# Second feed-forward: B and C in one product, one decay matrix for both directions of the scan, the state's factor as the scale of the exponential

**Profiler page.** How to read it: one execution, slowest core, us unless ns; L and a number is a source line. 1 busy time by engine, 2 the same in 40 slices (tenths; PEclk the granted TensorE clock), 3 DMA queues, 4 the chain that set the end, 5 groups by cost and what they waited for, 6 DMA issues and landing times. The chain is left out here.

```text
span 3595.0 us, 68386 instructions
## 1 busy us (share of the span) xinstructions
PE 2780.8 (77%) x19338; PEld 2159.6 (60%) x19338; DVE 2294.9 (64%) x6663; ACT 1709.0 (48%) x4840; POOL 940.4 (26%) x908
## 2 busy tenths in 40 slices
PE   4999984991876906699999998688885777739993
PEld 2666654991766906366766666455652544429993
DVE  4666653666674674677777776488884677734555
ACT  1333332663663626344444443466662555515664
POOL 0222334662342415011111111000001133332442
PEclk9999996996887958799999999799997888959997
DMA  5111102334221214000000000000001000002225
GB/s 175 48 53 53 53 31 57 83 84 155 86 61 53 63 56 153 4 1 1 0 0 0 0 0 1 26 19 24 18 18 54 9 23 18 24 29 57 64 61 164
DMA packets 142548, 168.56 MB, mean 47 GB/s; under 512 B 19920, under 2 KB 118224, under 8 KB 141776
## 3 DMA queue, kind: packets, MB, share of 16 engines
q1 hardware_dynamic: 117744, 120.77, 11.2%
q0 software_dynamic: 21504, 44.74, 3.5%
q10 hardware_dynamic: 3168, 1.49, 0.2%
HBM read 115.87 MB, written 51.05 MB: 46 GB/s over the span
## 5 line engine op out<-in xcount | busy, mean ns | idle before, releaser
L1084 POOL DMA_INDIRECT y_rows<-ffn_e_rows_out,ffn_e_scatter_at x352 | 340.1, 966 | 437.0 <-DVE ffn_e_rows_out L1112 253.6
L1225 PE MATMUL bank<-ffn_e_xT,ffn_e_mine 128*128 128x128 f32 x3360 | 438.7, 278 | 2.1 <-ACT ffn_e_xT L1158 1.4
L1225 PEld LDWEIGHTS bank<-ffn_e_xT,ffn_e_mine 128*128 128x128 f32 x3360 | 409.4, 195 | 3.4 <-ACT ffn_e_xT L1158 2.2
L828 POOL DMA_INDIRECT sorted_rows<-ffn_r_h,ffn_r_slot x320 | 317.2, 991 | 318.6 <-issue 318.3
L1160 ACT ACTIVATE ffn_e_mine<-constants 128x512 f32 (+1 forms) x352 | 250.2, 712 | 125.9 <-issue 71.3
L1235 PE MATMUL bank<-ffn_e_mine,ffn_e_hid 128*128 128x128 f32 x1968 | 278.1, 276 | 3.0 <-DVE ffn_e_hid L1136 2.5
L1132 DVE TENSOR_TENSOR ffn_e_hid<-ffn_e_act,bank 128x256 f32<-128x256 f32 (+1 forms) x280 | 136.1, 486 | 223.5 <-ACT ffn_e_act L1185 172.9
L1235 PEld LDWEIGHTS bank<-ffn_e_mine,ffn_e_hid 128*128 128x128 f32 x1968 | 247.5, 192 | 6.0 <-DVE ffn_e_hid L1136 5.6
L2408 ACT ACTIVATE gnn_prob<-bank,gnn_low 128x256 f32<-128x256 f32 x512 | 193.9, 490 | 51.6 <-DVE gnn_low L2326 51.6
L2326 DVE TENSOR_REDUCE gnn_low<-bank 128x2 f32<-128x512 f32 x256 | 159.0, 684 | 60.7 <-PE bank L2502 60.3
L819 POOL TENSOR_TENSOR ffn_r_rstd<-ffn_r_var,minus_half 128x4 f32<-128x4 f32 x48 | 49.8, 1038 | 501.5 <-DVE ffn_r_var L707 358.7
(11 more groups left out here) (483 smaller groups left out, 6760.7 us busy)
## 6 DMA issues: line engine op xcount, KB each, us to landing
g_adj<-in_adjT SPq DMA_DIRECT2D x48, 512.0 KB, 4.0
ffn_e_rows_in<-sorted_rows SPq DMA_DIRECT2D x346, 66.0 KB
ffn_c_y<-y_rows SPq DMA_DIRECT2D x80, 256.0 KB, 3.2
g_adj_rows<-in_adj SPq DMA_DIRECT2D x16, 512.0 KB, 4.6
gnn_adj<-in_adjT SPq DMA_DIRECT2D x16, 512.0 KB, 3.9
constants<-in_ffn SPq DMA_DIRECT2D x1, 6281.0 KB, 18.1
y_rows<-ffn_e_rows_out,ffn_e_scatter_at POOLq DMA_INDIRECT x352, 2.2
constants<-in_ffn SPq DMA_DIRECT2D x1, 5206.0 KB, 15.2
```

The costliest lines, as they stand in the source:

```text
L828: g.indirect_dma_start(self.c.sorted_rows, bass.IndirectOffsetOnAxis(self.slot[par][:, k, j:j + 1], 0), self.h[par][:, j, :], None).then_i ...
L1084: g.indirect_dma_start(c.y_rows, bass.IndirectOffsetOnAxis(scatter_at[par][:, k:k + 1], 0), rows_out[par][:, k, :], None).then_inc(scatter ...
L1225: ins = pe.matmul(chunk(part, ch), chunk(weights[:, i * HALF:(i + 1) * HALF], ch), x, start=True, stop=True)
```

**Starting point.**

- median of three runs: 3596.44 us (3595.86 to 3598.4)
- the profiled execution: its own time, and its span: 3596.79 us, 3595.0 us
- busy in the span: PE, DVE, ACT, POOL: 77%, 64%, 48%, 26%
- the 48 us from 1794 to 1842 (one turn of `ffn2`): PE, DVE, ACT, POOL busy: 44.46, 34.56, 21.73, 8.60 us
- the same: granted TensorE clock: 0.96

**Reference program.**

```python
def _hydra(u, in_w, conv_w, conv_b, dt_bias, A_log, Dp, fcD_w, norm_w, out_w):
    zxbcdt = u @ in_w.T                       # z 512, x 512, B 64, C 64, dt 8 + 8
    ...
    dt = softplus(dt + dt_bias)               # a forward and a flipped copy
    xBC = silu(causal conv of 3 taps over x, B, C)
    ...
    dA = jnp.exp(dt * -jnp.exp(A_log))        # A_log: one value for each of 8 heads
    dBx = jnp.einsum('blh,bln,blhp->blhpn', dt, B2, x2)
    def step(h, inp):
        dA_t, dBx_t, C_t = inp
        h = h * dA_t[:, :, None, None] + dBx_t
        return (h, jnp.einsum('bhpn,bn->bhp', h, C_t))
    ...                                       # scan over 64 tokens, both directions
    y = y_fw shifted by one + y_bw shifted by one
    y = y + x_og * jnp.repeat(x_og @ fcD_w.T + Dp, P, axis=-1)
    yg = y * silu(z)
    yg = yg * rsqrt(mean(yg ** 2) + 1e-05) * norm_w
    return yg @ out_w.T
```

**Modification.**

`conv_bc` is now laid out on 128 partitions, B on the lower 64 and C on the upper 64. B and C come from one product of four steps instead of two of four, and their convolution and tanh run once on 128 partitions. GpSimd masks `dt` itself (`dt_run`), and the factor `-exp(A_log)` of a head is given to ScalarE as the scale of the exponential, which now runs head by head. GpSimd adds the two masked copies of `dt` (`dt_both`), VectorE adds the two masked triangles of B·C (`g_both`), and GpSimd multiplies both into `factor`. VectorE makes one decay matrix for each head, `exp * factor`, and TensorE multiplies it with `xtok`, which no longer has to be multiplied with `dt`.

```diff
 # GpSimd
                     for d in range(2):
                         g.wait_ge(dt_ready, t + 1)
-                        g.tensor_tensor(a_run[d][:], per_head(am[...], P), masks[:, d, None, :]..., ALU.mult).then_inc(a_run_ready, 1)
-                    for d in range(2):
-                        g.wait_ge(xtok_ready, t + 1)
-                        g.tensor_tensor(heads(xdt[d][:]), heads(xtok[:]), per_head(dt[...], HD2), ALU.mult).then_inc(xdt_ready, 1)
+                        g.tensor_tensor(dt_run[d][:], per_head(dt[...], P), masks[:, d, None, :]..., ALU.mult).then_inc(dt_run_ready, 1)
+                    g.wait_ge(dt_run_ready, t * 2 + 2)
+                    g.tensor_tensor(dt_both[:], dt_run[0][:], dt_run[1][:], ALU.add).then_inc(dt_both_ready, 1)
+                    g.wait_ge(dt_both_ready, now)
+                    for half in range(2):
+                        part = slice(half * 4, half * 4 + 4)
+                        g.wait_ge(g_both_ready, t + 1)
+                        g.tensor_tensor(factor[:, part, :], dt_both[:, part, :], g_both[:, None, :]..., ALU.mult).then_inc(factor_ready, 1)
+                    g.wait_ge(xtok_ready, t + 1)
                     g.wait_ge(g8_ready, t + 1)
                     g.tensor_tensor(heads(term[:]), heads(xtok[:]), per_head(g8[:], HD2), ALU.mult).then_inc(term_ready, 1)
 # VectorE
-                    then(v, v.scalar_tensor_tensor(dt[:], u[:], 0.0, s[:], ALU.max, ALU.add), sp, n + 14)
-                    v.tensor_tensor(am[:], dt[:], neg_a[:], ALU.mult).then_inc(dt_ready, 1)
-                    then(v, tap_last(bcpad, conv_bc, w["convb_bc"], bc, range(2)), conv, t * 4 + 3)
-                    then(v, tap_more(1, bcpad, conv_bc, bc, range(2)), conv, t * 4 + 4)
-                    tap_more(0, bcpad, conv_bc, bc, range(2)).then_inc(bc_ready, 1)
+                    v.scalar_tensor_tensor(dt[:], u[:], 0.0, s[:], ALU.max, ALU.add).then_inc(dt_ready, 1)
+                    then(v, tap_last(bcpad, conv_bc, w["convb_bc"], bc, range(1)), conv, t * 4 + 3)
+                    then(v, tap_more(1, bcpad, conv_bc, bc, range(1)), conv, t * 4 + 4)
+                    tap_more(0, bcpad, conv_bc, bc, range(1)).then_inc(bc_ready, 1)
...
                     v.wait_ge(gm_ready, t + 1)
+                    v.tensor_tensor(g_both[:], gm[:, 0, :], gm[:, 1, :], ALU.add).then_inc(g_both_ready, 1)
                     for half in range(2):
                         v.wait_ge(D_exp, t * 2 + half + 1)
-                        for d in range(2):
-                            v.tensor_tensor(decay[2 * d + half][:], B[6 + half][:]..., gm[:, d, None, :]..., ALU.mult).then_inc(decay_ready, 1)
+                        v.wait_ge(factor_ready, t * 2 + half + 1)
+                        v.tensor_tensor(decay[half], B[6 + half][:]..., factor[:, half * 4:half * 4 + 4, :], ALU.mult).then_inc(decay_ready, 1)
 # ScalarE
-                        a.activation(B[6 + half][:], B[6 + half][:], ACT.Exp).then_inc(D_exp, 1)
+                        for k in range(4):
+                            one = B[6 + half][:, k * P:(k + 1) * P]
+                            ins = a.activation(one, one, ACT.Exp, scale=neg_a[:, half * 4 + k:half * 4 + k + 1])
+                        ins.then_inc(D_exp, 1)
 # TensorE
-                    for j in range(2):
-                        for k in range(KC):
-                            ins = mm(B[6][0:NS2, j * P:(j + 1) * P], in_w[:, k, 2 * IN2 + j * NS2:2 * IN2 + (j + 1) * NS2], tokens(stT[:, k]), ...)
+                    for k in range(KC):
+                        ins = mm(B[6][:, 0:P], in_w[:, k, 2 * IN2:2 * IN2 + 2 * NS2], tokens(stT[:, k]), start=(k == 0), stop=(k == KC - 1))
...
-                    pe.wait_ge(decay_ready, t * 4 + 4)
-                    pe.wait_ge(xdt_ready, t * 2 + 2)
+                    pe.wait_ge(xtok_ready, t + 1)
                     for hd in range(HEADS2):
-                        for d in range(2):
-                            ins = mm(B[5][...], decay[2 * d + hd // 4][:, hd % 4, :], xdt[d][...], start=(d == 0), stop=(d == 1))
+                        if hd % 4 == 0:
+                            pe.wait_ge(decay_ready, t * 2 + hd // 4 + 1)
+                        ins = mm(B[5][...], decay[hd // 4][:, hd % 4, :], xtok[...], start=True, stop=True)
```

More of the change, by code:

```diff
@@ L1709 @@
     w_fx=(P, IN2), b_fx=(P, IN2), w_x=(P, IN2), b_x=(P, KC), w_slice=(P, P), b_slice=(P, IN2), temp=(P, HEADS2),
-    in_w=(P, KC * PROJ2), conv_x=(P, KC * TAPS2), convb_x=(P, KC), conv_bc=(NS2, 2 * TAPS2), convb_bc=(NS2, 2),
+    in_w=(P, KC * PROJ2), conv_x=(P, KC * TAPS2), convb_x=(P, KC), conv_bc=(P, TAPS2), convb_bc=(P, 1),
     dt_bias=(P, 2 * HEADS2), a_log=(P, 2 * HEADS2), skip=(P, HEADS2), fcd=(P, KC * HEADS2), norm_w=(P, IN2),
@@ L1720, in phase_ffn2 @@
     conv_x = w["conv_x"].rearrange("p (k n) -> p k n", k=KC)
-    conv_bc = w["conv_bc"].rearrange("p (k n) -> p k n", k=2)
+    conv_bc = w["conv_bc"][:, None, :]
     hy_out = w["hy_out"].rearrange("p (k n) -> p k n", k=KC)
@@ L1758, in phase_ffn2 @@
         xT = sb("xT", [P, KC, P])
-        bcpad, bc, tbc = sb("bcpad", [NS2, 2, 2, TAPS2 - 1 + SL]), sb("bc", [NS2, 2, 2, SL]), sb("tbc", [NS2, 2 * P])
+        bcpad, bc, tbc = sb("bcpad", [P, 1, 2, TAPS2 - 1 + SL]), sb("bc", [P, 1, 2, SL]), sb("tbc", [P, P])
         Bt, Cpad = sb("Bt", [NS2, P]), sb("Cpad", [NS2, P + 2])
-        dtr, u, m, e, e2, r, s, s2, poly, dt, am = (sb(n, [P, 2 * HEADS2]) for n in (
-            "dtr", "u", "m", "e", "e2", "r", "s", "s2", "poly", "dt", "am"))
-        gm = sb("gm", [P, 2, P])
+        dtr, u, m, e, e2, r, s, s2, poly, dt = (sb(n, [P, 2 * HEADS2]) for n in (
+            "dtr", "u", "m", "e", "e2", "r", "s", "s2", "poly", "dt"))
+        gm, g_both = sb("gm", [P, 2, P]), sb("g_both", [P, P])
         xtok = sb("xtok", [P, IN2])
-        xdt = [sb(f"xdt{i}", [P, IN2]) for i in range(2)]
-        a_run = [sb(f"a_run{i}", [P, HEADS2, P]) for i in range(2)]
-        decay = [c.spare["ffn2"][:, q * 4 * P:(q + 1) * 4 * P].rearrange("p (h t) -> p h t", h=4) for q in range(4)]
+        dt_run = [sb(f"dt_run{i}", [P, HEADS2, P]) for i in range(2)]
+        dt_both, factor = sb("dt_both", [P, HEADS2, P]), sb("factor", [P, HEADS2, P])
+        decay = [c.spare["ffn2"][:, q * 4 * P:(q + 1) * 4 * P].rearrange("p (h t) -> p h t", h=4) for q in range(2)]
         g8, term, yg, yn = sb("g8", [P, HEADS2]), sb("term", [P, IN2]), sb("yg", [P, IN2]), sb("yn", [P, IN2])
@@ L1775, in phase_ffn2 @@
          xc_ready, bc_ready, tx_ready, tbc_ready, xT_ready, bct_ready, sp, spm_ready, spe_ready, dt_ready, G_ps,
-         gm_ready, xt_ps, xtok_ready, g8_ready, term_ready, a_run_ready, xdt_ready, D_ps, D_exp,
+         gm_ready, g_both_ready, xt_ps, xtok_ready, g8_ready, term_ready, dt_run_ready, dt_both_ready, factor_ready, D_ps, D_exp,
          decay_ready, y_ps, y_sum, yg_ready, ms_ready, ve_ready, rstd_ready, yn_ready, yT_ps, ygT_ready, ot_ps,
@@ L1781, in phase_ffn2 @@
              "xc_ready bc_ready tx_ready tbc_ready xT_ready bct_ready sp spm_ready spe_ready dt_ready G_ps "
-             "gm_ready xt_ps xtok_ready g8_ready term_ready a_run_ready xdt_ready D_ps D_exp "
+             "gm_ready g_both_ready xt_ps xtok_ready g8_ready term_ready dt_run_ready dt_both_ready factor_ready D_ps D_exp "
              "decay_ready y_ps y_sum yg_ready ms_ready ve_ready rstd_ready yn_ready yT_ps ygT_ready ot_ps "
@@ L1797, in turn @@
                         g.wait_ge(dt_ready, t + 1)
-                        g.tensor_tensor(a_run[d][:], per_head(am[:, d * HEADS2:(d + 1) * HEADS2], P),
-                                        masks[:, d, None, :].broadcast_to([P, HEADS2, P]), ALU.mult).then_inc(a_run_ready, 1)
-                    for d in range(2):
-                        g.wait_ge(xtok_ready, t + 1)
-                        g.tensor_tensor(heads(xdt[d][:]), heads(xtok[:]), per_head(dt[:, d * HEADS2:(d + 1) * HEADS2], HD2),
-                                        ALU.mult).then_inc(xdt_ready, 1)
+                        g.tensor_tensor(dt_run[d][:], per_head(dt[:, d * HEADS2:(d + 1) * HEADS2], P),
+                                        masks[:, d, None, :].broadcast_to([P, HEADS2, P]), ALU.mult).then_inc(dt_run_ready, 1)
+                    g.wait_ge(dt_run_ready, t * 2 + 2)
[4 more added lines that the diff above has]
+                        g.wait_ge(g_both_ready, t + 1)
+                        g.tensor_tensor(factor[:, part, :], dt_both[:, part, :], g_both[:, None, :].broadcast_to([P, 4, P]),
+                                        ALU.mult).then_inc(factor_ready, 1)
+                    g.wait_ge(xtok_ready, t + 1)
                     g.wait_ge(g8_ready, t + 1)
@@ L1916, in turn @@
                         soft_b(t + 1, 1 - par, 1)
-                    n = t * 14
+                    n = t * 13
                     v.wait_ge(xpad_ready, t + 1)
@@ L1946, in turn @@
                     v.wait_ge(bc_ready, t + 1)
```

(39 more changed lines are left out.)

**Predicted.** It took most of a turn as bound by TensorE, but the scan by a chain through VectorE, GpSimd and ScalarE. Its terms summed to +0.4 to +0.5 us a turn, +7 us over 16 turns: 3604 us, range 3578 to 3632.

**Effect.** Change in run time: +1.3%.

| | before | after |
|---|---|---|
| median | 3597.52 us (3589.09 to 3604.12, 8 runs beside the changed kernel) | 3641.86 us (3636.35 to 3652.12, 7 runs) |
| ratio to before | 1 | 1.0127, 95% interval 1.0111 to 1.0142 |
| span of the profiled execution | 3595.0 us | 3642.9 us |
| length of a turn of `ffn2`, median | 47.85 us | 51.11 us |
| of it at the half TensorE clock, median | 3.4 us | 10.2 us |

The change made the kernel about 44 us slower. The prediction had the direction, with 3604 us, but the time lies outside its range of 3578 to 3632 us. The length of a turn is taken from the start of one first masking pass of GpSimd to the next. From the first to the last turn it took 715.1 us before and 763.0 us after, 47.9 us more, which is the whole growth of the span.

What follows compares the result with a forecast made beforehand.

Steps and rivals of the forecast that it cites:

- VectorE's SBUF-only steps stand still while GpSimd works, so a third GpSimd pass makes xT end 0.4 us later: In the scan, `dt_both` was to run about 1.9 us until about 1801.8, so xT ends near 1802.2 instead of 1801.8.
- the other terms: Second exponentials, 1.2 instead of 0.58 us, and the decays behind them, 0.69 us instead of 2 x 0.687, were to cancel.
- The strongest way to end faster: xT slips in ahead of `dt_both`: In the scan, the chain from B·C on would then start about 1 us earlier, giving a time of about 3580 us.
- B, C and dt come about 0.5 us earlier: At the scan's start, one VectorE step and half of a product fewer were to bring these about 0.5 us earlier.
- The exponentials in four steps cost 0.6 us, the halved decays give it back: In the scan's second half, exponentials take 1.2 instead of 0.58 us, decays 0.69 us instead of 2 x 0.687; these cancel.
- The y products' saving turns into waiting: The y product falls from 3.75 to about 1.9 us, but TensorE then waits for ScalarE's copy of swT.
- A second drop of the clock as an upward risk, 1.6 us a turn, 25 us in all, caused by the shorter y: Ahead of the pooling products, a second thin stretch could bring 3 us at half clock, costing about 1.6 us a turn.

Runs made afterwards that it cites:

- the last fills: The changed kernel with `dt_both` held back until B and C are ready and TensorE's waits filled with unread products; 3556.31 us, ratio to before 0.9882.

**Why the prediction was right in direction and too small in size.**

**The main cause.** The new GpSimd pass `dt_both` (128x1024, both operands in SBUF) runs exactly when VectorE comes to Bt, the step that finishes B. Bt reads two SBUF tensors, takes 0.28 us when undisturbed and stands on the path to the B·C products. It now takes 2.43 us. TensorE idles for 1.84 us in front of the B·C products, and its half-clock time in a turn grows from 3.4 to 10.2 us. Both together make a turn 51.1 instead of 47.9 us, 16 times. This is shown: with `dt_both` only held back until B and C were ready, all else as changed, the kernel took 3594.2 us instead of 3641.9 us, the time of before (0.9990 of it, interval 0.9976 to 1.0003).

**How much is the hold, and how much the clock.** Four kernels were run: `dt_both` in its place or held back, and TensorE's waits empty or filled with products that nothing reads. Median lengths of a turn:

| | waits empty | waits filled |
|---|---|---|
| `dt_both` beside Bt | 51.1 us, 10.2 at half clock | 47.3 us, none |
| `dt_both` held back | 47.8 us, 6.8 at half clock | 45.3 us, none |

At full clock the hold costs 47.3 - 45.3 = 2.0 us a turn, which is Bt's 2.43 - 0.28 = 2.15 us almost whole. With the waits empty it costs 3.3 us, and brings 3.4 us more of half clock along. The two filled kernels do not have the same fills: with `dt_both` beside Bt there are 768 columns before the wait for B and C and 1280 behind the y products, with it held back 1536 behind the y products alone; so the 2.0 us are good to a few tenths at best.

**Step by step.**

- *VectorE's SBUF-only steps stand still while GpSimd works, so a third GpSimd pass makes xT end 0.4 us later; with the other terms cancelling, that is the whole sum, +0.4 to +0.5 us a turn.* This is the step that failed. The mechanism was right, but the sum had the wrong step held, too small a delay, and nothing at all for TensorE's clock, which stood beside it as a risk only. xT is not held (0.68 us); the step behind it, Bt, is, for 2.15 us. Counted from silu(z), C is ready after 17.35 us instead of 16.43, which is 0.9 us later and not 0.4. The turn as a whole grew by 3.3 us, with 6.8 us more of it at half clock. `dt_both` was put at 1.9 us, like the masking passes, and took 2.88 us in its place and 2.35 us away from it; the difference fits a wait for xT, which had started just ahead of it. The working was also inconsistent: with GpSimd busy until 1801.8 us and xT's 0.68 us behind it, xT would end near 1802.5 us, 0.7 us later. And of the four steps in 2.79 us that it read as held, only the first was (1.88 us); the other three took 0.34 us each, after the pass had ended. The Trainium skill, "SBUF — State Buffer", section "SBUF: two separate sides", describes an exclusive lock between a VectorE step that has two SBUF inputs, or runs in a mode with two ports, and a GpSimd instruction that reads SBUF: whichever of the two starts first has the shared ports for the whole instruction. The traces agree: Bt, with two SBUF inputs, ended 0.14 us behind `dt_both`; xT, which got in first, ran at full speed; and steps that read one SBUF tensor, X, took their usual 0.28 to 0.30 us in the middle of the pass.
- *The strongest way to end faster: xT slips in ahead of `dt_both`.* xT did slip in, and the time did not fall. One short step's escape says nothing while another short step follows it on the same path. The order hardly matters for that second step: xT and `dt_both` together took 2.89 us with xT first, and by their lengths alone (0.68 + 2.35, an estimate) would take 3.0 us the other way round; Bt comes behind both either way.
- *B, C and dt come about 0.5 us earlier.* Right: the stretch from silu(z) to the first masking pass fell from 10.6 to 10.1 us. With the B and C part of the change alone in the kernel before, C was ready 0.75 us sooner after the first masking pass, and the whole took 3599.3 us, no less than before: more half clock came with it.
- *The exponentials in four steps cost 0.6 us, the halved decays give it back.* The instructions behaved so: the four steps, which last 0.34 us each and overlap, took 1.11 us instead of 0.58 us, and a half's decays fell from 1.29 to 0.69 us.
- *The y products' saving turns into waiting.* Right: TensorE's wait for ScalarE's copy of swT grew from 0.82 to 3.12 us, and with the y products issued twice it fell to 1.34 us and the kernel took 3642.9 us, the same.
- *A second drop of the clock as an upward risk, 1.6 us a turn, 25 us in all, caused by the shorter y.* The drop came, at the pooling products, but its weight and its cause were wrong. In weight, the clock's part was not a risk beside the sum but larger than the whole sum: filling the waits with products that nothing reads gave 3.8 us a turn back, more than the 3.3 us by which the turn had grown, and the half-clock stretch that was there before, over the scan's products, had doubled as well, from 3.4 to 6.8 us. In cause, doubling the y products left both stretches of half clock as they were, while moving `dt_both` took 3.4 us of half clock away.

**Why the change brought no gain even without the hold.** With `dt_both` held back the sum of y comes 2.5 us sooner after the first masking pass than before (15.3 instead of 17.8 us). Behind it TensorE waits 3.8 us for ScalarE, whose softmax pieces did not get shorter, and then runs the dense pooling products at half clock, 5.72 us for the eight instead of 3.67 us. The turn ends after 47.8 us, as before. Filling that wait, and the two short ones in front of the exponents, made it 45.3 us and the kernel 3556.3 us, 1.2% under before. How much of these 1.2% the fills would have given the kernel before, which has 3.4 us at half clock in most turns, was not measured; so it stays open how much of the gain belongs to the change.

The half clock after thin stretches fits what the Trainium skill, "TensorE: Matmul & The Clock Gate", section "Part 1: The HAM clock gate", states: the clock is halved or full by how busy TensorE has been recently. The traces here show both levels, 0.50 and 1.00, and the full one all through the median turn once the waits were filled.

**What to carry to other kernels.**

When work moves to GpSimd, look which VectorE steps that read two SBUF tensors will run beside it, all of them in their order and not the first only: a step of 0.28 us can take as long as the GpSimd pass, and one wait that starts the pass a little later can give everything back (here 48 us). Where TensorE's clock falls in thin stretches, price a delay or a saved product together with the stretch behind it: a saving that turns into a TensorE wait can come back as half clock on the next dense products. Whether the clock is what limits is quickly told by filling the waits with products that nothing reads.

**What the runs showed of the hardware.**

- A VectorE step that reads two SBUF tensors and comes to a GpSimd pass already running does not slow down, it stands until that pass ends: 2.43 us for a step of 0.28 us in all 16 turns (2425 to 2431 ns; it ended 142 to 147 ns behind the pass), and 1.87 us for steps of 0.34 us beside the masking passes. A TENSOR_SCALAR on one SBUF tensor, `bc` from `bcpad` in the kernel before, stood as well, 1.91 us for 0.33 us.
- SBUF operands alone do not make a step stand. BATCH_NORM_STATS2 from X to ST, both in SBUF, took 0.28 to 0.30 us in the middle of the 2.35 us of `dt_both`, 60 times in the kernel that held it back; and steps with one operand in PSUM took their usual time there too (`gm`, 0.43 us).
- GpSimd seems to wait in its turn: `dt_both` took 2.88 us where xT had started 6 to 8 ns ahead of it, and 2.35 us elsewhere.
- A GpSimd addition of two 128x1024 tensors took 2.35 us; multiplying one broadcast column with a broadcast mask into the same shape took 1.9 us. Both are 1024 columns out; they differ in what they read.
- The length of a turn did not follow the chain smoothly. Without `dt_both` and with it held back, kernels with different work, the median turns were both 47.78 us, and most single turns lay within 0.05 us of it; with the hold, with the y products once or twice, they were 51.11 and 51.20 us. The time at half clock was 6.8 us in the first two and 10.2 us in the others. The kernel before had 47.85 us and 3.4 us, but its turns varied from 46.6 to 48.8 us. In the filled kernels, at full clock, the turns took 47.3 and 45.3 us. So small differences of work may be hidden in these times, and what sets the steady values was not tested.
- The granted clock fell without any long wait of TensorE. In the kernel before, no idle gap of TensorE between the first and the last masking pass was longer than 1.01 us, and most turns still had 3.4 us at half clock; with the last fills, gaps of up to 1.29 us stood in turns with none.
- Matrix work added to TensorE's waits, about 5 us of busy time a turn, made the changed kernel 52 us faster (3641.9 to 3590.1 us; 1.27% over the kernel before on the one chip, 0.19% under it on the other).
